# Conditioned tokens built with features on the partitions: row turning moved to VectorE, logits by four tiles, low-rank products by 64 x 128

### What does this kernel compute?

```python
xt     = x @ W.T + b + (x @ A[slot]) @ B[slot] * 2       # 1024 tokens (32 sequences of 32), 512 features; A and B of rank 16, one of 32 slots per sequence
scores = softmax(xt @ router_w + router_b) + router_bias  # 16 experts
idx    = two best experts of the two best groups of four
y      = sum over the chosen of gate * (silu(xt @ w1 + b1) * (xt @ w2 + b2) @ w3 + b3)
z      = (silu(xt @ sw1 + sb1) * (xt @ sw2 + sb2)) @ sw3 + sb3   # the shared expert, 256 wide
out    = x + y + z
```

### What does the change do?

The product of the conditioned tokens is made with its operands exchanged, so that a bank holds 128 features on the partitions and 512 tokens as columns. ScalarE evicts each bank twice, with the bias: once as float32 (`xtT_whole`) and once as the high part. PE's turning of the tiles is gone. For the rows that are stored to DRAM, VectorE turns 32x32 blocks of `xtT_whole`, and they are stored by four transfers for each half of the tokens, in pieces of 128 features; the host lays out the gathered experts' first weights (`w12_turned`) to fit the order of features that comes out. The low-rank products have 64 rows and 128 tokens, with 128 features as weights, in two turns over pairs of banks so that both row halves of PE are used. The logits come from four tiles at once, accumulated in one bank and turned by one transpose for each half. Loads of x are by half and 128 features; the shared weights are loaded and split at other places in the order, the low parts of the second half are made after its choice of experts, and bank numbers change.

```diff
+            by_quarter = xt_rows.rearrange("(n b t) (q c) -> n q t b c", n=HALVES_T, t=COLS, q=QUARTER)
+            for n in range(HALVES_T):
+                sp.wait_ge(xt_ready, KC * (n + 1))
+                for q in range(QUARTER):
+                    sp.dma_start(by_quarter[n, q], xt_turned[n][q * COLS:(q + 1) * COLS]).then_inc(xt_stored[n], 16)
...
+            def whole_xtT(n, m):
+                act.wait_ge(cond_done, n * KC + (m | 1) + 1)
+                act.activation(xtT_whole[n][:, m, :], cond_bank(n, m)[:], ACT.Identity, bias=condb_sb[:, m:m + 1]
+                               ).then_inc(xt_whole, 1)
+
+            def hi_xtT(n, m):
+                act.activation(xtT_split[n][0][:, m, :], cond_bank(n, m)[:], ACT.Identity, bias=condb_sb[:, m:m + 1]
+                               ).then_inc(xtT_hi, 1)
...
+            def copy_lgT(n):
+                act.wait_ge(lgT_done, n + 1)
+                act.activation(lgT[:], bank[7][:, 0:P], ACT.Identity, bias=rb_col[:, 0:1]).then_inc(lgT_copied, 1)
...
+            act.wait_ge(small_in, 16 * 6)
+            for m in range(KC):
+                whole_xtT(0, m)
+                hi_xtT(0, m)
+            act.wait_ge(zeros_set, 1)
+            act.wait_ge(lora_in[3], 16)
+            for k in range(K):
+                act.dma_start(y_rows[k * T:(k + 1) * T, :].rearrange("(i p) d -> p i d", p=P),
+                              zeros[:].unsqueeze(1).to_broadcast([P, TILES, DIM])).then_inc(rows_zeroed, 16)
+            hi_loraB(2)
+            copy_loraA(2)
+            hi_sw12(0)
+            hi_lhT(2)
+            hi_loraB(3)
+            copy_lgT(0)
+            copy_loraA(3)
+            exps(0)
+            hi_lhT(3)
+            hi_sw12(1)
+            for m in range(KC):
+                whole_xtT(1, m)
+            for m in range(KC):
+                hi_xtT(1, m)
+            copy_lgT(1)
+            exps(1)
...
-            def add_cond(i):
-                dve.wait_ge(cond_done, i + 1)
-                if i >= XT_RING:
-                    dve.wait_ge(xt_stored[i % XT_RING], 16 * (i // XT_RING))
-                dve.tensor_tensor(xt_place(i), cond_bank(i)[:], condb_sb[:], ALU.add).then_inc(xt_ready, 1)
...
+            def turn_xt(n, m):
+                dve.wait_ge(xt_whole, n * KC + m + 1)
+                dve.transpose(xt_turned[n][:, :, m * COLS:(m + 1) * COLS], xtT_whole[n][:, m, :]).then_inc(xt_ready, 1)
...
+            mask_lh(1)
+            for m in range(KC):
+                turn_xt(0, m)
+                lo_xtT(0, m)
+            lo_lora(2)
+            lo_sw12(0)
+            mask_lh(2)
+            lo_lora(3)
+            shift_logits(0)
+            mask_lh(3)
+            choose(0)
+            lo_sw12(1)
+            dve.wait_ge(lgT_done, 1)
+            for m in range(KC):
+                turn_xt(1, m)
...
+            shift_logits(1)
+            choose(1)
+            for m in range(KC):
+                lo_xtT(1, m)
             hidden(0)
...
+            def cond_first(k):
+                w_hi, w_lo = (part[:, k, :] for part in condW_split)
+                x_hi, x_lo = (part[:, k, :] for part in xT_split[0])
+
+                def over_dims(w, x, start):
+                    for m in range(KC):
+                        pe.matmul(cond_bank(0, m)[:], w[:, m * P:(m + 1) * P], x, start=start, stop=False)
+
+                pe.wait_ge(condW_hi, k + 1)
+                pe.wait_ge(xT_hi, k + 1)
+                over_dims(w_hi, x_hi, k == 0)
+                pe.wait_ge(condW_done, k + 1)
+                over_dims(w_lo, x_hi, False)
+                pe.wait_ge(xT_done, k + 1)
+                over_dims(w_hi, x_lo, False)
...
+            def cond_second(m, first, last):
+                if m >= 1 and first == 0:
+                    pe.wait_ge(xtT_hi, m)
                 for k in range(first, last):
+                    pe.wait_ge(xT_done, KC + k // 2 + 1)
+                    product(cond_bank(1, m)[:], [part[:, k, m * P:(m + 1) * P] for part in condW_split],
+                            [part[:, k, :] for part in xT_split[1]], start=(k == 0), stop=False)
...
-            def cond_lora(g):
-
-                pe.wait_ge(lhT_done, g + 1)
-                pe.wait_ge(loraB_done, g + 1)
-                for n, (p, q) in enumerate(((0, 0), (0, 1), (1, 0))):
-                    for i in range(2 * g, 2 * g + 2):
-                        rows = slice(i % 2 * P // 2, (i % 2 + 1) * P // 2)
-                        mm = pe.matmul(cond_bank(i)[:], lhT_split[p][rows, 0:P], loraB_split[q][rows, g % 2, :],
-                                       start=False, stop=(n == 2))
-                        if n == 2:
-                            mm.then_inc(cond_done, 1)
...
+            def cond_lora(n):
+
+                for turn in range(2):
+                    for m in range(0, KC, 2):
+                        if turn == 1:
+                            pe.wait_ge(cond_half, n * KC + m + 2)
+                        for g in range(2 * n, 2 * n + 2):
+                            pe.wait_ge(lhT_done, g + 1)
+                            pe.wait_ge(loraB_done, g + 1)
+                            for p, q in ((0, 0), (0, 1), (1, 0)):
+                                last = g % 2 == 1 and p == 1
+                                for i in range(2):
+                                    rows, at = slice(i * P // 2, (i + 1) * P // 2), g % 2 * GT + i * P
+                                    c = m + (i + turn) % 2
+                                    mm = pe.matmul(cond_bank(n, c)[:, at:at + P],
+                                                   loraB_split[q][rows, g % 2, c * P:(c + 1) * P],
+                                                   lhT_split[p][rows, g % 2, :], start=False, stop=(last and turn == 1))
+                                    if last:
+                                        mm.then_inc((cond_half, cond_done)[turn], 1)
+
+            def logits_turned(n):
+                pe.wait_ge(xt_whole, KC * (n + 1))
+                pe.wait_ge(small_in, 16 * 6)
+                if n >= 1:
+                    pe.wait_ge(shifted, n)
                 for k in range(KC):
-                    mm = pe.transpose(bank[2 + i % 2][:, k * P:(k + 1) * P], xt_place(i)[:, k * P:(k + 1) * P], ident[:])
-                mm.then_inc(xt_turned, 1)
-
-            def logits_turned(q):
-                pe.wait_ge(xt_whole, 2 * q + 2)
-                if q >= 1:
-                    pe.wait_ge(shifted, q)
-                for i in range(2):
-                    for k in range(KC):
-                        mm = pe.matmul(bank[6][k * COLS:(k + 1) * COLS, i * P:(i + 1) * P],
-                                       rw_split[:, k].rearrange("p m e -> p (m e)").bitcast(F32), xtT_whole[i][:, k, :],
-                                       start=True, stop=True)
+                    for c in range(BATCH):
+                        mm = pe.matmul(bank[7][c * COLS:(c + 1) * COLS, 0:P], rw_sb[:, k, :],
+                                       xtT_whole[n][:, k, c * P:(c + 1) * P], start=(k == 0), stop=(k == KC - 1))
                 mm.then_inc(lgT_done, 1)
 
-            def logits(q):
-
-                if q == 0:
-                    pe.wait_ge(both_ready, 1)
-                pe.wait_ge(lgT_copied, q + 1)
-                for i in range(2 * q, 2 * q + 2):
-                    mm = pe.matmul(bank[6][:, 2 * P + i * E:2 * P + (i + 1) * E], lgT[:, (i % 2) * P:(i % 2 + 1) * P],
-                                   both[:], start=True, stop=True)
-                mm.then_inc(logits_done, 1)
+            def logits(n):
+                pe.wait_ge(lgT_copied, n + 1)
+                pe.transpose(bank[7][:, P:2 * P], lgT[:], ident[:]).then_inc(logits_done, 1)
...
+            cond_first(0)
+            cond_first(1)
+            cond_first(2)
             pe.wait_ge(consts_ready, 4)
             turn_lora(0)
+            cond_first(3)
             lora_h(0)
+            turn_lora(1)
+            cond_second(0, 0, KC // 2)
+            lora_h(1)
+            cond_second(0, KC // 2, KC)
+            cond_lora(0)
+            cond_second(1, 0, KC)
+            turn_lora(2)
+            cond_second(2, 0, KC)
+            lora_h(2)
+            logits_turned(0)
+            turn_lora(3)
+            cond_second(3, 0, KC // 2)
+            logits(0)
+            lora_h(3)
+            cond_second(3, KC // 2, KC)
+            cond_lora(1)
+            pe.wait_ge(sw12_done, 2)
+            shared_up(0, (0,))
+            logits_turned(1)
             shared_up(0, (1,), 0, KC // 2)
+            logits(1)
+            shared_up(0, (1,), KC // 2, KC)
```

More of the change, by code:

```diff
@@ L27 @@
 GROUPS, PER_GROUP, LIM, K = 4, 4, 2, 2
-PAIRS = 4
+BATCH = 4
 TOP = 8
@@ L221, in program @@
         condW_in = [sem(f"condW_in{k}") for k in range(KC)]
-        xT_in = [sem(f"xT_in{c}") for c in range(XCHUNKS)]
+        xT_in = [sem(f"xT_in{c}") for c in range(HALVES_T * KC)]
         sw12_in = sem("sw12_in")
@@ L238, in program @@
```

(114 more changed lines are left out.)

352 lines of the change are left out of this document (89 added, 263 removed).

### Where does the old version spend its time?

One profiled execution on the slowest core, in us unless ns is written; L12 is line 12 of the kernel. 1 busy time (PEld: TensorE's weight loads), 2 busy tenths in 40 slices (PEclk: granted clock), 3 DMA queues, 4 the chain that ended last, 5 costly groups with the idle time before them and its releaser, 6 DMA issues.

```text
span 134.6 us, 2304 instructions
## 1 busy us (share of the span) xinstructions
PE 128.7 (96%) x837; PEld 102.0 (76%) x837; DVE 89.5 (66%) x217; ACT 49.3 (37%) x89; POOL 21.0 (16%) x36
## 2 busy tenths in 40 slices
PE   6899999999989999999999999999999999999992
PEld 6667667687566587788878888988688888888891
DVE  1857565526498996889999945545644269997731
ACT  3571365183683464621953455433021210000000
POOL 7746202000000000100018200004550000000000
PEclk9999999999999999999999999999999999999999
DMA  3999999999940089507404999402233999522322
GB/s 107 323 317 330 370 394 302 410 402 387 379 158 27 27 215 333 211 5 285 183 0 96 285 315 372 186 1 78 83 139 77 385 364 396 193 85 86 120 111 78
DMA packets 13788, 28.99 MB, mean 215 GB/s; under 512 B 1904, under 2 KB 2160, under 8 KB 13648
## 3 DMA queue, kind: packets, MB, share of 16 engines
q1 hardware_dynamic: 8752, 17.56, 37.3%
q10 hardware_dynamic: 3808, 7.08, 14.0%
q0 software_dynamic: 1216, 4.20, 9.7%
HBM read 19.40 MB, written 9.44 MB: 214 GB/s over the span
## 4 chain that ended last, share of the span: by engine, by line
PE 76%; DMA 8%; DVE 8%; ACT 4%; issue 2%; DVEq 0%
PE bank L1028 56%; DMA lora_raw<-in_lora,lora_row 6%; PE bank L1259 5%; PE bank L1273 3%; PE bank L1095 2%; DMA slot_i<-in_seq_slot 2%; PE bank L1105 2%; DVE xt_ring L731 1%; PE bank L1336 1%; PE bank L1253 1%; PE bank L1114 1%; PE bank L1072 1%; DVE xT_l L700 1%; DVE sw_l L700 1%; PE bank L1084 1%
## 5 line engine op out<-in xcount | busy, mean ns | idle before, releaser
L1028 PE MATMUL bank<-xtT_h,sw_h 128*128 128x512 f32 x32 | 13.1, 410 | 0.0
L1028 PE MATMUL bank<-xtT_h,w12e_h 128*128 128x512 f32 x32 | 13.1, 409 | 0.0
L1028 PE MATMUL bank<-condW_h,xT_h 128*128 128x512 f32 x29 | 12.5, 432 | 0.5 <-DVE condW_l L700 0.5
L1028 PE MATMUL bank<-xtT_h,sw_l 128*128 128x512 f32 x32 | 12.5, 392 | 0.0
L1028 PE MATMUL bank<-xtT_h,w12e_l 128*128 128x512 f32 x32 | 12.5, 391 | 0.0
L1028 PE MATMUL bank<-xtT_l,sw_h 128*128 128x512 f32 x32 | 12.5, 390 | 0.0
L1028 PE MATMUL bank<-xtT_l,w12e_h 128*128 128x512 f32 x32 | 12.5, 390 | 0.0
L1001 DVE SCALAR_TENSOR_TENSOR x_sb<-rows_sb,val,x_sb 128x512 f32<-128x512 f32 x16 | 11.7, 747 | 0.2
L1028 PE MATMUL bank<-condW_l,xT_h 128*128 128x512 f32 x29 | 11.4, 392 | 0.0
L1028 PE MATMUL bank<-condW_h,xT_l 128*128 128x512 f32 x29 | 11.3, 391 | 0.0
L1007 DVE TENSOR_TENSOR x_sb<-x_sb,bank 128x512 f32<-128x512 f32 (+1 forms) x9 | 5.6, 626 | 4.7 <-PE bank L1028 4.7
(11 more groups left out here) (200 smaller groups left out, 282.4 us busy)
## 6 DMA issues: line engine op xcount, KB each, us to landing
y_rows<-zeros ACTq DMA_DIRECT2D x2, 2048.0 KB, 12.2
rows_sb<-y_rows SPq DMA_DIRECT2D x8, 512.0 KB, 7.3
xt_rows<-xt_ring SPq DMA_DIRECT2D x8, 256.0 KB, 4.5
x_sb<-in_x SPq DMA_DIRECT2D x1, 2048.0 KB, 9.6
w_ring<-in_w SPq DMA_DIRECT2D x4, 512.0 KB, 9.3
out<-x_sb ACTq DMA_DIRECT2D x7, 256.0 KB, 2.1
xT_raw<-in_xT SPq DMA_DIRECT2D x3, 512.0 KB, 6.5
sw_raw<-in_sw SPq DMA_DIRECT2D x1, 1024.0 KB, 6.4
```

Of the source, the lines that this page charges most:

```text
L1028: mm = pe.matmul(out, a[p], b[q], start=(start and n == 0), stop=(stop and n == 2))
```

### What were the times without the change?

| | before |
|---|---|
| time, median of 3 runs | 137.07 us (136.75 to 137.29) |
| profiled execution, its own time | 136.36 us |
| its span | 134.6 us |
| PE busy | 128.7 us (96%) |
| VectorE (DVE) busy | 89.5 us (66%) |
| ScalarE (ACT) busy | 49.3 us (37%) |
| GpSimd (POOL) busy | 21.0 us (16%) |
| PE's share of the chain that ended last | 76% |
| DMA moved | 28.99 MB, mean 215 GB/s |

### Did it help?

Change in run time: -3.6%.

The kernel after takes 131.87 us (median of 4 runs, 131.54 to 132.98), the kernel before 136.99 us (4 runs). The ratio is 0.964, with a 95% interval of 0.958 to 0.970. The profiled execution took 131.54 us. Times here are medians over the executions of a kernel, without those that took over 1.5% longer than its fastest.

The account below looks back on a forecast made before the run. PE, in order and busy 96% of the span, was taken as the bound. 4.7 + 1.2 - 1.2 - 1 = 3.7 us, plus part of 1.2 us idle, was counted as 4.2 us: 132.9 us, range 129.8 to 137.3.

Parts of the forecast that it names:

- The turns of tiles: PE's first stage: turning eight tiles, 0.59 us each in the chain, goes away, 4.7 us saved.
- The logits' transposes: PE: short turns of 0.62 us for each of four pairs become two transposes, about 1.2 us less.
- The router's products: PE's products with the router's weights: stay at 0.57 us for a pair, in fewer and longer groups.
- The low-rank products: PE: 3.8 us in all becomes 96 products of 128 columns, estimated 5 us with weight loads, 1.2 more.
- The new wait for the first bank's evictions: PE waits after the first half's low-rank part for two evictions of its first bank, about 1 us.
- The 1.2 us of idle time between 35 and 45 us: PE's only slack seen in the kernel before; up to 1.2 us of it may go as well.
- Four low parts on VectorE: Four of 0.68 us between expert choice and counting chain, 2 us later there; delay counted as hidden behind dense units.
- The strongest way to end slower: Short low-rank products neither overlap nor hide weight loads: 14.2 us against 3.8, kernel about 141.6 us; slower given 0.11.

### Why was the prediction right, and which terms were off?

**The direction and the time.** Forecast were 132.9 us and a gain of 4.2 us, because PE's program is in order and nearly full; measured were 131.87 us, a gain of 5.1 us. The main cause is PE's own instruction time ahead of the counting products that open the routing: the same work up to that point took 51.5 us before and 46.5 us after, with idle time of 2.1 and 2.6 us in it. The largest single part are the 32 turns of tiles that went, 3.7 us. With 32 idle turns put back on PE the kernel after took 134.5 us, 2.6 us more; with the turns made twice in the kernel before it took 139.5 us, 2.65 us more. That much would not show if PE had only waited for others.

**How near the number came is partly luck.** The two largest terms were mis-sized and made the forecast 1.9 us too good: the turns (4.7 us forecast, 3.7 measured) and the low-rank products (1.2 us more forecast, 2.1 measured). Savings that the forecast did not have outweigh them: 1.5 us in the products with the condition matrix, 0.8 us around the low-rank A, 0.45 us in the router's and the shared expert's products, less 0.2 us for a later start.

**The turns of tiles, priced at 4.7 us: too much.** The price was 0.59 us for four, read from the chain of waits. That row begins at the end of the work before and runs to the end of the last turn, and the next product starts before that. From start to start four turns take 0.35 to 0.43 us where no wait stands and the large products follow, 0.66 us in the two groups ahead of the logits' and the low-rank products, 3.7 us for all eight groups. The long product behind a group takes 0.31 us in place of 0.23, at six places, which makes 4.2 us for the turns with what they cost their neighbours.

**The logits' transposes, priced at 1.2 us less: right by luck.** The forecast took 0.62 us for each of four pairs and the same for each of two transposes, 2.5 us down to 1.2 us; measured were 1.56 us down to 0.23 us. Both ends were too high, and by the same amount. The router's products, forecast unchanged, went from 2.3 to 2.0 us.

**What was missed on the gain side: the long products are cut up less often.** The 96 products with the condition matrix took 24.8 us before and 23.3 us after, though they are as many and as long. In the kernel before, where a product of 512 columns is followed by one on part of the rows or columns of the array, it takes 0.32 us from start to start in place of 0.23, and the first one behind such a piece 0.34. Fewer interruptions, those by turns included, make about 0.8 of the 1.5 us. About 0.6 us stand elsewhere, at four products of the kernel before between 5.9 and 8.2 us, beside its first waits for loads and split parts (0.34 to 0.44 us each), and are no effect of the cuts; with the turns made twice, in the same order of products, the 96 took 24.4 us. The Trainium skill, "TensorEngine Tiling (Array Packing)", section "Key Properties", states that a change of tiling mode drains TensorE; the 0.32 us against 0.23 us ahead of such a piece agrees, and ahead of a turn of 128x128, which changes no mode, the trace has 0.23 us. The change of mode is not all: behind a turn, and behind a wait, the first long product takes 0.31 to 0.34 us too. Idle turns put between the long products brought back only 0.2 of these 1.5 us (23.5 us); no run puts back the pieces on part of the array.

**The low-rank products, priced at 1.2 us more: too little.** They took 3.7 us before and 5.8 us after, 2.1 us more. The forecast had put full overlap of the row halves at 2.8 us, from the rate of 512 columns, and 5 us with weight loads. The halves do overlap: their products start together, 0.01 us apart. But a product of 128 columns occupies its half for 0.112 us, twice what 128 columns take at the rate of the long ones. With all of them on one half the pair took 0.223 us in place of 0.111, and the kernel 141.1 us. The Trainium skill, "TensorE: Matmul & The Clock Gate", section "Why this matters for your kernels", says that products on distinct row groups run concurrently; the starts 0.01 us apart and the doubling on one half agree. By the rows, what fills the 0.112 us is the load of each product's weights: in the kernel before two loads of low-rank weights follow each other after 0.105 us, and products of only 16 columns with loads of their own start every 0.112 us, from the second of a group on. With 512 columns the load hides behind 0.23 us of columns; with 128 columns (0.056 us) it cannot. That is read from the traces; no run takes the loads away alone.

**The new wait for the first bank's evictions, about 1 us: right, but not alone.** In the kernel after PE stood idle for 0.8 us there, 1.0 us for ScalarE's copy of the turned A, and 0.9 us for the low part of the shared weights. The 1.2 us of idle time between 35 and 45 us that the forecast hoped to win (0.7 us ahead of turns, 0.5 us ahead of low-rank products) did go, but the last of the new waits stands in the same stretch. The sum of idle time went from 2.1 to 2.6 us, about what the forecast counted (1 us more, 0.5 us less), though at other places. Putting turns back on PE filled 0.9 us of it, which is why they cost 2.6 us and not 3.3 us.

**Four low parts on VectorE ahead of the routing's counting chain: no cost seen.** From the counting products to the last sum both kernels take 75.1 us, and PE has no wait of note in there. No run moves the low parts alone. Moving the row turn to VectorE cost little or nothing: with its eight turns (689 ns each) left out the kernel took 131.15 us, 0.7 us less, with an interval that overlaps that of the kernel after.

**The strongest way to end slower, at 0.15 us for each short product with no overlap,** did not come true. Its price was too high, by the same reading as for the turns: with the overlap taken away a product took 0.112 us. The kernel then took 141.1 us, but only 5.3 us of the loss came from the products, less 2.2 us of idle time that they filled; the rest came from a clock that fell with them. By an estimate from these numbers the lost overlap alone gives 135 to 137 us, at most about the time of the kernel before (137.0 us).

### What carries over to other kernels?

When PE sets the stage, count a removed piece from its start to the start of the next one, not by its duration, and add what it cost its neighbours to be interrupted. Splitting products of 512 columns into products of 128 on the row halves keeps the overlap but not the rate, since each needs a weight load and the loads came 0.11 us apart; here that part took 5.8 us in place of 3.7 us. A landmark that both kernels share, here the counting products, tells at once on which side of it the time was won.

### What did the hardware show that was not expected?

- A product of 64 rows by 128 columns takes 0.112 us on its row half, against 0.056 us by the rate of long products; two halves side by side give a pair every 0.111 us. The weight loads of these products, of 128 columns each, follow each other after 0.105 to 0.112 us, and products with such loads but only 16 columns start every 0.112 us as well. For the turns of 128x128 a second load can follow after 0.057 us. The order of the halves in the program doesn't matter: with three products of one half ahead of three of the other, the first ones of both halves still started 0.01 us apart, and the kernel took 131.8 us.
- PE's clock can fall behind a set of low-rank products. With all of them on one half it fell to 0.50 (1.2 GHz) after 3.8 and 3.7 us of them without a gap, for 6.8 us and more each time. With both halves in use it fell only in some executions: one of the four of the kernel after has a mean clock of 0.986 and took 132.98 us, 1.1 us over the median; in a kernel with eight small idle products added the fall was seen right behind the low-rank set and a wait of 0.78 us, where products of 512 columns started every 0.42 us in place of 0.23 us, and in an execution without VectorE's row turns (134.17 us) it fell behind both sets (granted clock 0.75 from 28 to 32 us, 0.62 from 44 to 48 us). The kernel before had an execution of that kind too (139.46 us at a mean clock of 0.988), so the low-rank set in short products is not shown to be the cause with both halves in use. The Trainium skill, "TensorE: Matmul & The Clock Gate", Part 1, says that the gate which follows PE's activity was seen at full and at half rate only; the two spacings agree.
- VectorE's 32x32 turn of 128x512 float32 takes 689 ns, about as long as a subtraction of that size (667 ns).
